# Two more periods of weight matrices, a bf16 first radial layer, and packed edge records in a graph kernel

## The diff under test

A period has 14 gathered units in place of 18, and there are eleven periods in place of nine, so 44 units in place of 36 go by weight matrices, and 158 in place of 166 by gathers. The chunks of a matrix are built in the first nine units of a period (before: in the first thirteen), and the matrix is consumed in the last five.

The first radial layer took its attributes through a transposition on TensorE, a copy on VectorE and four f32 matmuls. Now the host lays the attributes out transposed; VectorE cuts each f32 block into three bf16 pieces in four dependent operations; the pieces are stored to HBM and read back by eight DMAs into a stack of 128 rows; two bf16 matmuls of 512 columns over this stack make the layer. `M1` is cut in the same manner before the first stage.

`src`, `dst` and the weight of an edge stand together in records laid out by the host, and one DMA loads them for seven units; before, three DMAs loaded them for each unit. The tiles of `h @ W_self` have 128 rows in place of 125, and their bias is added by VectorE in place of a matmul. The padding of the last unit is made by the host in place of DMAs at the start.

```diff
...
-U = 18
-NPER = 9
+U = 14
+NPER = 11
 VU = U + GE // (2 * SC)
 OFF = NPER * GE // (2 * SC)
 LEFT = NU - NPER * VU
+NUA = NU + 3
+COPIES = (0, 3, 6, 8)
...
-BUILDS = (2, 3, 2, 3, 2, 3, 2, 3, 2, 3, 2, 3, 2, 0, 0, 0, 0, 0)
-STEPS = (2, 1, 2, 1, 2, 1, 2, 1, 2, 1, 2, 1, 1, 1, 0, 1, 0, 1)
-HIS = (0, 0, 0, 0, 0, 0, 0, 0, 0, 0, 0, 0, 0, 9, 10, 10, 10, 10)
-SPOTS = {0: (0, 0, 0, 0), 2: (0, 1, 0, 1), 3: (1, 1, 0, 1)}
-TILED = (1, 3, 5, 7, 9)
+NTR = -(-N // P)
+BUILDS = (4, 3, 4, 3, 4, 3, 4, 4, 3, 0, 0, 0, 0, 0)
+STEPS = (2, 1, 2, 2, 1, 2, 2, 1, 2, 0, 1, 1, 0, 1)
+HIS = (0, 0, 0, 0, 0, 0, 0, 0, 0, 9, 10, 10, 10, 10)
+SPOTS = {0: (0, 0, 0, 0), 3: (1, 1, 0, 1), 4: (1, 1, 1, 1)}
+TILED = (1, 3, 5, 7)
+B = U // 2
...
-        m1_sb = sb("m1_sb", [P, 4, P])
+        m1_w = sb("m1_w", [P, 2, P], BF16)
+        rbf_sb = sb("rbf_sb", [P, 4 * P])
...
+        rec_sb = sb("rec_sb", [P, U, 24])
...
+                for c in range(COPIES[-1]):
+                    for half in range(2):
+                        act.dma_start(m1_w[c * R:(c + 1) * R, half, half * C:(half + 1) * C], m1_p[:, c % 3, :]).then_inc(s_m1_in, 16)
...
-        attr_t = flat23[:, 12552:12680]
+        stack = [mlp[:, 2048:2560].bitcast(BF16), edge_sb[:, 1120:1632].bitcast(BF16)]
+        pieces_1 = rbf_sb[:, 0:3 * P].bitcast(BF16).rearrange("p (b w n) -> p b w n", b=2, w=3)
+        left_1 = rbf_sb[:, 3 * P:4 * P]
...
-                def load_idx(u, k9, i):
-
-                    for j in range(2):
-                        sp.wait_ge(got1[(i + 1) % 2][j], k9 * (16 * G))
-                    sp.dma_start(idx_1[:, i % 3, :].rearrange("p (j g) -> p j g", g=G), unit_of(src_u, u)).then_inc(idx_in[i % 3], 16)
-
-                def load(u, use, i):
-
-                    s = i % 2
-                    sp.wait_ge(hot1[s], use)
-                    sp.dma_start(dsti_1[:, s, :].rearrange("p (j g) -> p j g", g=G), unit_of(dst_u, u)).then_inc(dst_in[s], 16)
-                    sp.dma_start(wgt[:, s, :].rearrange("p (j g) -> p j g", g=G), unit_of(w_u, u)).then_inc(dst_in[s], 16)
-
-                def load_attr(w, b, turn):
-
-                    sp.wait_ge(attr_tp, turn - 1)
-                    sp.dma_start(attr[:, b, :].rearrange("p (j n) -> p j n", j=2), unit_of(a16_u, w)).then_inc(attr_in[b], 16)
-
-                def load_tile(t, turn):
+                def load_rec(u, h):
+
+                    sp.dma_start(rec_i[:, h * B:(h + 1) * B, :], rec[ds(u, B)].rearrange("u p n -> p u n")).then_inc(rec_in[h], 16)
+
+                def rec_free(k7, uses):
+
+                    for s in range(2):
+                        sp.wait_ge(hot1[s], pz * R1 + k7 + uses[s])
+                        sp.sem_inc(s_turn, 1)
+                        for j in range(2):
+                            sp.wait_ge(got1[s][j], (k7 + uses[s]) * (16 * G))
+                        sp.sem_inc(s_turn, 1)
+
+                def load_attr(v, c):
+
+                    if not isinstance(v, int) or v >= 2:
+                        sp.wait_ge(split_done, pz * SPLITS + v - 1)
+                    sp.dma_start(attr[:, c % 2, :], row_of(attr16, v)).then_inc(attr_in[c % 2], 16)
+
+                def store_cut(v, c):
+
+                    sp.wait_ge(split_done, pz * SPLITS + v + 1)
+                    sp.dma_start(pc_tab[ds(v, 1)].rearrange("o w p e -> (o p) w e"), pieces_1[:, c % 2]).then_inc(cut_out[c % 2], 16)
+
+                def load_stack(v, k11, c):
+
+                    sp.wait_ge(cut_out[c % 2], (pz * ((STORES + 1 - c % 2) // 2) + k11 + (c // 2 + 1)) * 16)
+                    sp.sem_inc(s_turn, 1)
+                    if not isinstance(v, int) or v >= 2:
+                        sp.wait_ge(z1_ready, pz * NU + v - 1)
+                    for w in range(3):
+                        for a in range(COPIES[w], COPIES[w + 1]):
+                            sp.dma_start(stack[c % 2][a * R:(a + 1) * R, :], pc_tab[ds(v, 1), w].rearrange("o (f g) e -> (o f) (g e)", g=8)
+                                         ).then_inc(stack_in[c % 2], 16)
+
+                def load_tile(t, turn, n=P):
 
                     sp.wait_ge(tile_x1, turn)
-                    sp.dma_start(xt_in[0:TR, :], x[ds(t * TR, TR), :]).then_inc(tile_in, 16)
-                    sp.dma_start(ht_in[0:TR, :], h_tab[ds(t * TR, TR), :]).then_inc(tile_in, 16)
+                    sp.dma_start(xt_in[0:n, :], x[ds(t * P, n), :]).then_inc(tile_in, 16)
+                    sp.dma_start(ht_in[0:n, :], h_tab[ds(t * P, n), :]).then_inc(tile_in, 16)
...
                     with sp.Fori(0, NPER) as k:
                         for i in range(U):
-                            load_idx(start + (k * U + (i + 1)), k * UP + i // 2, i + 1)
-                            load(start + (k * U + i), pz * R1 + k * UP + i // 2, i)
+                            if i == 1:
+                                rec_free(k * UP, (0, 0))
+                                load_rec(start + (k * U + B), 1)
+                            if i == B + 2:
+                                rec_free(k * UP, ((B + 1) // 2, B // 2))
+                                load_rec(start + (k * U + U), 0)
                             for m in range(V_SUM[i], V_SUM[i + 1]):
-                                load_attr(k * VU + (m + 3), (m + 3) % 2, pz * NU + k * VU + (m + 3))
-                            if i in TILED:
-                                n = TILED.index(i) + 1
+                                load_stack(k * VU + (m + 3), k * (VU // 2), m + 3)
+                                store_cut(k * VU + (m + 5), m + 5)
+                                load_attr(k * VU + (m + 7), m + 7)
...
-                    def gather(use, n, i):
+                    def gather(use, i):
 
                         s = i % 2
-                        pool.wait_ge(idx_in[i % 3], n * 16 + 16)
                         for j in range(2):
                             pool.wait_ge(summed1[s][j], use)
                             pool.sem_inc(s_turn, 1)
@@ -627,14 +656,19 @@
                                 q = j * G + g
                                 pool.indirect_dma_start(
                                     out=rows_1[:, s, q, :], out_offset=None, in_=h_tab,
-                                    in_offset=bass.IndirectOffsetOnAxis(ap=idx_1[:, i % 3, q:q + 1], axis=0),
+                                    in_offset=bass.IndirectOffsetOnAxis(ap=rec_i[:, i, q:q + 1], axis=0),
                                 ).then_inc(got1[s][j], 16)
 
-                    with pool.Fori(0, R1 // 3) as k:
-                        for i in range(6):
-                            gather(pz * R1 + k * 3 + i // 2, pz * IDX_USES[i % 3] + k * 2 + i // 3, i)
-                    for e in range(4):
-                        gather(pz * R1 + (R1 // 3 * 3 + e // 2), pz * IDX_USES[e % 3] + (R1 // 3 * 2 + e // 3), e)
+                    with pool.Fori(0, NPER) as k:
+                        for i in range(U):
+                            if i % B == 0:
+                                pool.wait_ge(rec_in[i // B], rec_use(pz, k, i // B) * 16 + 16)
+                                pool.sem_inc(s_turn, 1)
+                            gather(pz * R1 + k * UP + i // 2, i)
...
-                def turn_attr(b, turn, half):
-
-                    pe.wait_ge(attr_in[b], half * 16 + 16)
-                    nc.tensor.transpose(ps[:, ZB, 0:P], attr[:, b, :], ident[:, :]).then_inc(attr_tp, 1)
-
-                def first(turn, r3_before):
-
-                    pe.wait_ge(attr_copied, turn + 1)
+                def first(b, half, r3_before):
+
+                    pe.wait_ge(stack_in[b], half * 128 + 128)
                     pe.wait_ge(r3_ready, r3_before)
-                    for q in range(4):
-                        mm = nc.tensor.matmul(ps[:, ZA, q * P:(q + 1) * P], m1_sb[:, q, :], attr_t, start=True, stop=True)
+                    for h in range(2):
+                        mm = nc.tensor.matmul(ps[:, ZA, :], m1_w[:, h, :], stack[b][:, h * 512:(h + 1) * 512], start=(h == 0), stop=(h == 1))
                     mm.then_inc(z1_ready, 1)
 
                 def second(turn):
 
                     pe.wait_ge(r1_ready, turn + 1)
+                    pe.wait_ge(r2_ready, turn)
...
-                def step_c(k, m):
-
-                    turn = pz * NU + k * VU + (m + 2)
-                    pe.wait_ge(r2_ready, turn)
-                    turn_attr((m + 3) % 2, turn + 1, pz * (NU // 2) + k * (VU // 2) + (m + 3) // 2)
...
-                    nc.tensor.matmul(tile_ps[0:TR, :], ones[:, 0:TR], bias_sb[:, :], start=True, stop=False)
                     for b in range(2):
-                        mm = nc.tensor.matmul(tile_ps[0:TR, :], hT[:, b * P:b * P + TR], ws_sb[:, b, :], start=False, stop=(b == 1))
+                        mm = nc.tensor.matmul(tile_ps[0:n, :], hT[:, b * P:b * P + n], ws_sb[:, b, :], start=(b == 0), stop=(b == 1))
...
-                def copy_attr(turn, z1):
-
-                    dve.wait_ge(attr_tp, turn + 1)
```

(171 more changed lines are left out.)

79 lines of the change are left out of this document (35 added, 44 removed).

## The program it belongs to

```python
# first layer (x: 6250 x 256)
h = relu(layernorm(x))
gathered = (h @ W_neighbor)[src] * edge_weight[:, None]
x = x + h @ W_self + segment_sum(gathered, dst) + bias
# second layer, radial network (edge_attr_16: 206250 x 16, hidden width 64)
r = silu(edge_attr_16 @ M1)
r = silu(r @ M2)
r = silu(r @ M3)
tpw = (r @ M4).reshape(-1, 4, 64)      # weights of the messages of the second layer
```

## The kernel as it stood

| | |
|---|---|
| time, median of 3 runs | 4101.23 us (4094.8 to 4106.37) |
| time of the profiled execution | 4095.95 us |
| its span | 4094.2 us |
| busy over the span: PE / DVE / ACT / POOL | 91% / 70% / 50% / 70% |
| busy in 980 to 1320 us (340 us of the first stage): PE / DVE / ACT / POOL | 330.48 / 209.92 / 144.82 / 254.42 us |
| granted clock of PE in 980 to 1320 us | 0.99 |
| DMA share and rate in 980 to 1320 us | 0.58, 160 GB/s |

### Profiler output for the unedited kernel

How to read it: one execution, slowest core, us unless ns; L and a number is a source line. 1 busy time by engine, 2 the same in 40 slices (tenths; PEclk the granted TensorE clock), 3 DMA queues, 4 the chain that set the end, 5 groups by cost and what they waited for, 6 DMA issues and landing times. The chain is left out here.

```text
span 4094.2 us, 88515 instructions
## 1 busy us (share of the span) xinstructions
PE 3707.7 (91%) x23398; PEld 2857.7 (70%) x23398; DVE 2875.4 (70%) x7520; ACT 2035.3 (50%) x6662; POOL 2868.0 (70%) x3000
## 2 busy tenths in 40 slices
PE   3999999999999999987999999999999999999974
PEld 2787787878788787875666666666666666666654
DVE  6656556565756656456888888888888888888866
ACT  4434434343434434255555555555565565555532
POOL 5777777777777777707777777777777777777702
PEclk9999999999999999999999999999999999999987
DMA  6655556565655556575444444444444444444423
GB/s 208 172 147 160 155 153 168 141 171 142 173 152 157 162 146 174 146 236 148 132 133 134 133 133 132 133 133 134 132 133 132 133 135 133 132 132 133 132 81 114
DMA packets 633403, 596.45 MB, mean 146 GB/s; under 512 B 414102, under 2 KB 485927, under 8 KB 632376
## 3 DMA queue, kind: packets, MB, share of 16 engines
q0 software_dynamic: 142384, 386.86, 33.5%
q1 hardware_dynamic: 453156, 146.30, 14.5%
q10 hardware_dynamic: 37576, 59.98, 4.3%
HBM read 500.61 MB, written 92.25 MB: 145 GB/s over the span
## 5 line engine op out<-in xcount | busy, mean ns | idle before, releaser
L1191 POOL DMA_INDIRECT work<-up_tab,work x1616 | 1539.5, 953 | 496.7 <-issue 451.7
L1474 ACT ACTIVATE work<-work 128x64 f32<-128x64 f32 x4848 | 1201.4, 334 | 835.4 <-DMA work<-up_tab,work 835.4
L628 POOL DMA_INDIRECT acc<-h_tab,edge_sb x1328 | 1255.4, 945 | 457.1 <-issue 425.8
L1502 PE MATMUL ps<-mlp,work 128*128 128x128 f32 x3232 | 763.4, 318 | 151.5 <-DVE work L1547 141.0
L1502 PEld LDWEIGHTS ps<-mlp,work 128*128 128x128 f32 x3232 | 491.5, 192 | 480.4 <-issue 290.8
L1489 PE MATMUL ps<-m_diag,work 128*128 128x512 f32 x1616 | 802.4, 619 | 10.1 <-DMA work<-r_tab 10.1
L820 PEld LDWEIGHTS ps<-work,acc 128*128 128x128 f32 x5312 | 669.3, 193 | 186.4 <-issue 168.0
L820 PE MATMUL ps<-work,acc 128*128 128x128 f32 x5312 | 681.5, 276 | 10.8 <-DVE work L953 10.8
L1505 PE MATMUL ps<-mlp,work 128*128 128x32 f32 x3232 | 628.5, 277 | 0.0
L1504 PE MATMUL ps<-mlp,work 128*128 128x32 f32 x3232 | 497.2, 236 | 0.0
L1505 PEld LDWEIGHTS ps<-mlp,work 128*128 128x128 f32 x3232 | 492.8, 193 | 0.0
(11 more groups left out here) (241 smaller groups left out, 4076.7 us busy)
## 6 DMA issues: line engine op xcount, KB each, us to landing
r_tab<-acc ACTq DMA_DIRECT2D x202, 256.0 KB
work<-r_tab SPq DMA_DIRECT2D x202, 256.0 KB, 3.0
work<-up_tab,work POOLq DMA_INDIRECT x1616
acc<-h_tab,edge_sb POOLq DMA_INDIRECT x1328
mlp<-in_edge_attr SPq DMA_DIRECT2D x198, 64.0 KB
h_tab<-work SPq DMA_DIRECT2D x10, 640.0 KB, 6.7
work<-x_tab SPq DMA_DIRECT2D x1, 6400.0 KB, 21.2
x_tab<-mlp ACTq DMA_DIRECT2D x50, 125.0 KB
```

The costliest lines, as they stand in the source:

```text
L628: pool.indirect_dma_start(out=rows_1[:, s, q, :], out_offset=None, in_=h_tab, in_offset=bass.IndirectOffsetOnAxis(ap=idx_1[:, i % 3, q:q + ...
L1191: pool.indirect_dma_start(out=rows_g[:, s, q, :], out_offset=None, in_=table, in_offset=bass.IndirectOffsetOnAxis(ap=idx[:, s, q:q + 1], a ...
L1474: last = nc.scalar.activation(x1s[:, j, v, g, :], rows_g[:, s, q, (v + 1) * C:(v + 2) * C], ACT.Copy, scale=sh[:, s, a:a + 1])
L1502: nc.tensor.matmul(bank[:, 0:4 * W], pair[:, 2, :], hot[:, 1:5, :].rearrange("p a w -> p (a w)"), start=(g == 0), stop=False)
```

## Measured

Change in run time: +1.6%.

The changed kernel takes 4167.81 us, median of 4 runs (4161.04 to 4173.15), against 4098.01 us for the kernel before in the same comparison. The ratio is 1.0162, with a 95% interval of 1.0146 to 1.0179: the change makes the kernel slower by 70 us.

What follows compares the result with a forecast made beforehand. GpSimd's gathers were taken to bound the first stage, with TensorE staying behind. Some 80 us saved on gathers, less 40 us lost in chunk units, left about 40 us: 4058 us predicted, between 4005 and 4125 us.

Steps and rivals of the forecast that it cites:

- the gathers of GpSimd pace the first stage: First stage: GpSimd issues 1328 gathers, one per 1.27 us, almost never waiting, and sets the pace; TensorE stands just behind.
- 64 gathers fewer are worth some 80 us: First stage, GpSimd: 8 of 166 gathered units go, 64 gathers at 1.27 us each, some 80 us off.
- TensorE would lose over 100 us of work: First stage: bf16 radial layer replaces 209.7 us of f32 matmuls, two more periods add some 80 us; net over 100 us less.
- The price of the cut: VectorE, first stage: four operations per unit to cut the attributes, at an estimated 0.3 us each.
- the loss per period: Nine chunk units of fourteen: VectorE needs about 10.5 us against 10.1 us of gathers; 3 to 4 us lost, 40 over eleven.
- The way to a slower kernel: Chunks in all four slots expose the round trip: 12 us per chunk unit, over 130 us lost, 4140 us; slower had chance 0.23.

## Afterwards

### Why the prediction was wrong

It forecast 4058 us, faster by 40 us; the kernel takes 4167.81 us, slower by 70 us. The main cause is VectorE's in-order list in the units that build chunks of a weight matrix. The change raised the number of chunks from 2.5 to 3.6 per unit and put the four operations of the attribute cut (0.24 + 0.29 + 0.24 + 0.30 us), in place of one copy of 0.29 us, in front of the one-hots that ScalarE and TensorE wait for. With three of these four operations left out and everything else kept, stores and stacks too, the kernel took 4036.47 us in one execution, 131 us less. The density alone does not do it, as that run kept it; nor does the cut alone: with the cuts kept and the old periods put back, 2.5 chunks per unit, the kernel took 4090.68 us.

Point by point:

- That the gathers of GpSimd pace the first stage was right for the kernel before. With the new radial layer kept and the old periods put back, TensorE had 13 of 176 us less to do per period, and the kernel took 4090.68 us, 0.3% less than before. The Trainium skill, page "Perfetto Trace Analysis", section "Identifying the Most-Contended Engine", says that matmul busy time is not a good measure of how close TensorE is to its roofline, the most it could do. The trace agrees: TensorE was 97% busy in the first stage before, and what was taken from it hardly showed.
- That 64 gathers fewer are worth some 80 us was right as a possibility: with VectorE relieved of most of the cut, the kernel was 69 us faster than before. In the change itself the gain could not show, as GpSimd waited 201.8 us (before: 26.8 us) for TensorE to free its buffers.
- That TensorE would lose over 100 us of work was too much: up to the last gather its busy time fell by 70 us, from 1612.5 to 1542.6 us, at a lower granted clock.
- The price of the cut was right: four operations at an estimated 0.3 us, measured 0.24 to 0.30 us.
- The step that failed is the loss per period. The forecast summed VectorE's work in a chunk unit to about 10.5 us, compared it with the 10.1 us of eight gathers, and took 3 to 4 us lost per period, 40 us in all. The loss is 14.1 us in an average period, 155 us over eleven: eight chunk units at 11.2 us (8.5 us over the pace of the gathers), a first unit with the turn of the loop at 19.1 us (9.0 us over), less 3.3 us that the dense units make up. And the sum was not even too low: VectorE is busy 9.45 us per chunk unit. (Records of successive VectorE operations overlap, by 0.09 us between the two one-hots of one chunk in the trace, so adding up mean durations gives too much.) The unit takes longer than its busiest engine works, and the reading that fits, argued and not shown by itself, is that VectorE, ScalarE and TensorE hand each chunk on in order, so that what delays the one delays the next. Moving the cut, with the same busy time, out of the stretch with the one-hots of the edges and behind the next chunk gave 4117.89 us, 50 us less, by estimate some 30 of them beyond what that run's higher granted clock explains.
- The first unit of a period had no term in the sum. Before the change it took 15.6 us on average, and in the one looked at GpSimd gathered through it without a wait; now it takes 19.1 us, and in the one looked at GpSimd waits 7.1 us in it for TensorE's sums. TensorE stands still for 2.9 us at the turn of the loop, and later 2.3 us for ScalarE's scaling of a chunk. With three of the four operations of the cut left out, the first unit took 15.3 us on average, with the same idle time at the turn (2.8 us) and the same chunk in its first slot. So neither of these two lengthens it by itself.
- The way to a slower kernel that the forecast named, chunks in all four slots whose round trip no longer hides, chunk units of 12 us, 130 us lost and 4140 us, is close to what happened (11.2 us, 155 us, 4167.81 us), and got a chance of 0.23. That its time came so close is in part luck: 12 us a unit would lose 1.9 us in each of nine units, 188 us over eleven periods, and 130 us lost against 80 us gained give 4151 us. Its weight on the round trip was too broad: with ScalarE and TensorE doing one piece of three per chunk, the kernel took 4127.53 us in one execution, 40 us less, against the 131 us of VectorE's part.
- The same section of the Trainium skill, page "Perfetto Trace Analysis", says to optimize the engine with the highest occupancy first, and to judge TensorE by its weight loads (or its share of peak) in place of its matmul time. The trace agrees: in the eight chunk units of one period VectorE is 84% busy, GpSimd 68%, TensorE's weight loads 64% and ScalarE 52%, and VectorE was the engine whose relief showed.

What stays open: why the granted clock is lower after the change (0.97 on average in the chunk units, against 1.00 before), which by estimate goes with some 25 of the 155 us lost; the two periods that ran at 1.00 took 154.0 and 153.5 us in place of 156.0. Nor was it tried to move the cuts into the five dense units, where VectorE is busy 48% of the time.

### What to carry to other kernels

An engine that has slack over a whole period can still set the pace in part of it: sum its list per stretch, and where several engines hand work round in order through one or two buffers, count the delay of every hand-over, not the busy time. New work for such an engine is better set by itself between two hand-overs than into a stretch that already holds other work, and best, as far as this case lets one guess, into a part where the engine idles. Here the cuts did not slow the kernel at 2.5 chunks a unit, and three of their four operations cost 131 us at 3.6. Before moving work off a pacing engine, see that the next one keeps up in its worst stretch: here the buffers hold two units, and the stretch that is too slow has nine.

### What the runs showed of the hardware

At the turn of the period's loop TensorE's first matmul is preceded by an idle time that no releaser explains: 27.9 us over ten turns after the change, 18.9 us over eight before. In the turn at 860 us it is 2.9 us, and VectorE's first instruction has 2.99 us; in one turn of the kernel before they are 2.3 and 3.1 us, and GpSimd issues on through it. That idle time alone did not make the first unit of a period long: with three of the four operations of the cut left out it stayed at 2.8 and 3.0 us, in as many turns, and the first unit took 15.3 us on average, before 15.6 us.
